# VectorE ends a tile before it makes the next tile's targets: an order inside one step of a graph and expert layer

## The chip, the cores and the metric

One core of one Trainium2 chip runs the whole kernel. The metric is device time in microseconds (us), median of the runs.

## The reference, cut to what matters

```python
x = x + gnn(layernorm(x), W, bias, src, dst, edge_weight)      # 12500 nodes x 256, 212500 edges
x = x + ffn(layernorm(x), gamma, beta, Wr, br, W1, b1, W2, b2) # 8 experts, the best two of each node

def gnn(x, W, bias, row, col, val):
    h = x @ W
    return segment_sum(h[col] * val[:, None], row) + bias      # rows are sorted
def ffn(x, ...):
    xn = (x - mean) * rsqrt(var + 1e-5) * gamma + beta
    logits = xn @ Wr + br; w = softmax of the top two
    y = sum over e of w[e] * (gelu(xn @ W1[e] + b1[e]) @ W2[e] + b2[e])
```

## The kernel before, in words

**Before the main stage** (up to about 870 us) the kernel sorts the edges by node into *units* of 1024 edges (128 partitions x 8) in DRAM, writes the table `h` = layernorm(x) @ W, and splits the weights into a high and a low fp16 part. There are 208 units.

**The main stage** walks over NT = 98 tiles of 128 nodes. It is a loop of 109 *steps* that each engine writes out for itself, and the engines meet only at semaphores. A tile needs three or four units, and one of these *visits* is, on TensorE, 16 matmuls: gathered rows (`stage`) against a 0/weight matrix, the *target*. A unit whose edges belong to two tiles is visited twice. There are 350 visits.

- **GpSimd** (L804) gathers a unit with 8 indirect DMAs into one of RU = 4 buffers. It may start on unit u when the last visit of unit u - 4 is done (SyncE tells it, L686), and tells TensorE of a finished unit from the middle of the next one (L803).
- **TensorE**, step t: `chunks(t)` (L1898 to L1910), the visits of tile t, each waiting for its gathered unit and its target; with i = t - 4, `hidden(i)` (L1959), the first layer of one expert for a *set* of four tiles; `expert(i - 1)` (L1979), the second layer of the expert before, three quarters of it; `transposes(t)` (L1924), which need the normalised tile; the last quarter of the expert; in each eighth step `b2_terms(c)` (L1997), the biases of a new set; `logits(t)` (L1931).
- **ScalarE**: the transposed tile (L962), the gelus (L977, L979), loads and stores.
- **VectorE**, step t, in one stream that runs strictly in order: `rest(t)`, the targets of tile t that did not fit into `ahead`; `ahead(t + 1)`, the targets of the next tile; `ranks(t - 1)`; `epilogue(t)` (L1491 to L1479: two residual adds out of PSUM, statistics, a Newton root, normalisation), which waits until `chunks(t)` is done (`s_agg`); `slots(t - 1)`; `h_low(i)` (L1543); `add_expert(i - 1)` (L1561), which adds the expert's four quarters to the output; `add_b2` (L1553) in each eighth step; the tile's low part and its two best experts (`x_low`, `top2`, `choose`).

A target is made by L1423, L1426 and twice L1434. The ring of targets has TR = 8 places, so that a target may be written when the visit eight before it is done; `ahead` takes min(8, all) visits of a tile, and with three or four visits that is all of them, so that `rest` is empty. Each of `rest` and `ahead` reads three bounds from SBUF into registers first (L1441).

Of 98 tiles, those with t mod 8 in 0 to 3 (and the last four) go through all experts, as *sets* c = 0 to 12 of four tiles; the others are routed to their two experts after the main stage. Set c meets its first expert in step t = 8c + 4. There `b2_terms(c)` overwrites the PSUM banks which held the results of the last expert of set c - 1, so it waits for `add_expert` of that expert:

```python
def b2_terms(c):                                            # TensorE
    pe.wait_ge(s_wT, c + 1)
    for q in range(SB):
        if q % 2 == 0:
            reached(pe, s_yadd, SB * (quad_b2(c) - 1) + q + 2)
        nc.tensor.matmul(half_bank(q), wT[:, :], b2_t[:, q, :], start=True, stop=True).then_inc(s_y, 1)
```

In every other step `expert(i - 1)` waits for the `add_expert` of the step before. Set 0 has nothing to wait for, and set 12 comes in step 100, when no targets are left; 11 steps (t = 12, 20, ..., 92) have both this wait and an `ahead`.

**After the main stage** the routed rows are read, sent through their experts and added to the output.

Of the kernel before, what the change touches and what calls it, by code (L numbers as in the profile page):

```python
# [5 lines left out]
def gnn_moe_layer_kernel(  # L6
# [58 lines left out]
    NT = -(-N // P)  # L65
# [58 lines left out]
    with ctx:  # L124
# [424 lines left out]
        def reached(eng, s, value, gate=True):  # L549

            if isinstance(value, int):
                if value > 0:
                    eng.wait_ge(s, value)
                return
            eng.wait_ge(s, value)
            if gate:
                eng.sem_inc(s_gate, 1)
# [517 lines left out]
        def _(dve):  # L1075
# [341 lines left out]
            def target_rows(u, t, off):  # L1417
                i = u + off
                at = (u % RL) * WORDS
                listed_f = listed[:, :, :].rearrange("p u w -> p (u w)")  # L1420
                listed_h = listed_f.bitcast(fp16)
                reached(dve, s_list, 16 * (u + 1), gate=False)
                nc.vector.tensor_scalar(rel[:, :], listed_f[:, ds(at + RUN, RUN)], tile_no[:, ds(t, 1)], None,  # L1423
                                        ALU.subtract).then_inc(s_rel, 1)
                reached(dve, s_rel, i + 1, gate=False)
                nc.vector.tensor_tensor(  # L1426
                    equal[:, :, :, :], pair_no[:, :, :].unsqueeze(1).to_broadcast([P, RUN // 2, P, 2]),
                    rel[:, :].rearrange("p (j e) -> p j e", e=2).unsqueeze(2).to_broadcast([P, RUN // 2, P, 2]),
                    ALU.is_equal).then_inc(s_eq, 1)
                reached(dve, s_eq, i + 1, gate=False)  # L1430
                reached(dve, s_summed, i + 1, gate=False)
                for part in range(2):
                    two = listed_h[:, ds(2 * at + (4 + part) * RUN, RUN)].rearrange("p (j e) -> p j e", e=2)
                    made = nc.vector.tensor_tensor(  # L1434
                        target[:, ds((i % TR) * TGT + part * (TGT // 2), TGT // 2)].rearrange(
                            "p (j s e) -> p j s e", j=RUN // 2, e=2),
                        equal[:, :, :, :], two.unsqueeze(2).to_broadcast([P, RUN // 2, P, 2]), ALU.mult)
                made.then_inc(s_tgt, 1)

            def table(t, b, least, biggest):  # L1440
                return dve.value_load(t[0:1, ds(b, 1)], min_val=least, max_val=biggest)  # L1441

            def ahead(t):
                first = table(lo_i, t, 0, NU)
                end = table(ahead_i, t, 1, NU + 1)
                off = table(off_i, t, 0, 2 * NT)
                with dve.Fori(first, end) as u:
                    target_rows(u, t, off)

            def rest(t):  # L1450
                first = table(ahead_i, t, 1, NU + 1)
                end = table(end_i, t, 1, NU + 1)
                off = table(off_i, t, 0, 2 * NT)
                with dve.If(first < end):
                    with dve.Fori(first, end) as u:
                        target_rows(u, t, off)

            def normalise(out_ap, in_ap, s, base, twice=False):
                nc.vector.bn_stats(stats[0][:, :], in_ap).then_inc(s, 1)
                reached(dve, s, base + 1)  # L1460
                nc.vector.bn_aggr(mv[:, :], stats[0][:, :]).then_inc(s, 1)
                reached(dve, s, base + 2, gate=False)
                if twice:
                    nc.vector.tensor_scalar(ve[:, :], mv[:, 1:2], 1.0 + EPS, EPS * EPS, ALU.mult, ALU.add).then_inc(s, 1)
                else:
                    nc.vector.tensor_scalar(ve[:, :], mv[:, 1:2], EPS, None, ALU.add).then_inc(s, 1)
                reached(dve, s, base + 3, gate=False)
                nc.vector.tensor_scalar(rs[:, :].bitcast(i32), ve[:, :].bitcast(i32), -0.5, float(0x5F3759DF),
                                        ALU.mult, ALU.add).then_inc(s, 1)
                nc.vector.tensor_scalar(vh[:, :], ve[:, :], -0.5, None, ALU.mult).then_inc(s, 1)  # L1470
                for k in range(3):
                    reached(dve, s, base + 5 + 2 * k, gate=False)
                    nc.vector.scalar_tensor_tensor(rq[:, :], rs[:, :], rs[:, 0:1], vh[:, :], ALU.mult,
                                                   ALU.mult).then_inc(s, 1)
                    reached(dve, s, base + 6 + 2 * k, gate=False)
                    nc.vector.scalar_tensor_tensor(rs[:, :], rq[:, :], 1.5, rs[:, :], ALU.add,
                                                   ALU.mult).then_inc(s, 1)
                reached(dve, s, base + OWN, gate=False)
                return nc.vector.tensor_scalar(out_ap, in_ap, mv[:, 0:1], rs[:, 0:1], ALU.subtract, ALU.mult)  # L1479

            def epilogue(t):
                dense = t in set_of
                c, q = set_of.get(t, (0, 0))
                rows = acc[:, c % 2, q, :] if dense else accr[:, t % 2, :]
                dve.wait_ge(s_agg, t + 1)
                dve.wait_ge(s_xl[t % 2], 16 * (t // 2 + 1))
                if dense and c >= 2:
                    dve.wait_ge(s_ost, 16 * c)
                if not dense:
                    reached(dve, s_xst[t % 2], 16 * len([r for r in routed if r < t and r % 2 == t % 2]))  # L1490
                nc.vector.tensor_tensor(rows, xt[t % 2][:, :], psA[:, 0:D], ALU.add).then_inc(s_own3, 1)  # L1491
                dve.wait_ge(s_own3, OWN3 * t + 1)
                nc.vector.tensor_tensor(rows, rows, psA[:, D:2 * D], ALU.add).then_inc(s_x1, 1)
                dve.wait_ge(s_x1, t + 1)
                reached(dve, s_tr, t - 1)
                reached(dve, s_zst[t % 2], 16 * len([r for r in routed if r < t and r % 2 == t % 2]))
                normalise(zb[t % 2][:, :], rows, s_own3, OWN3 * t + 1, twice=True).then_inc(s_z, 1)
# [138 lines left out]
            def clear_rows():  # L1636
                dve.wait_ge(s_agg, NT)
                nc.vector.memset(b2_z, 0.0).then_inc(s_rest, 1)

            def b2_rows():  # L1640
                dve.wait_ge(s_b2f, 32)
                dve.wait_ge(s_rest, 1)
                route(nc.vector.tensor_scalar(b2_f[0:33, :], b2_f[0:33, :], WSCALE, None, ALU.mult))
                route(nc.vector.tensor_copy(b2_h[0:33, :], b2_f[0:33, :]))
                nc.vector.tensor_copy(b2_z[0:1, :], b2_h[0:1, :])
                nc.vector.tensor_tensor(b2_z[32:33, :], b2_f[32:33, :], b2_h[32:33, :], ALU.subtract).then_inc(s_rest, 1)

            def step(t):
                i = t - SB
                if t == NT:  # L1650
                    clear_rows()
                if t == NT + 2:
                    b2_rows()
                if t < NT:
                    rest(t)
                if t + 1 < NT:
                    ahead(t + 1)
                if t - 1 in place_of:
                    ranks(t - 1)
                if t < NT:  # L1660
                    epilogue(t)
                if t - 1 in place_of:
                    slots(t - 1)
                    if t - 1 == LAST:
                        blocks_table()
                if 0 <= i < NEX:
                    h_low(i)
                if 1 <= i <= NEX:
                    add_expert(i - 1)
                if 0 <= i < NEX and i % NE == 0:  # L1670
                    add_b2(i // NE)
                if t < NT:
                    if t not in place_of:
                        x_low(t)
                    top2(t)
                    if t in place_of:
                        choose(t)
                    elif set_of[t][1] == SB - 1:
                        differences(set_of[t][0])
                        finalise(set_of[t][0])  # L1680
                    if t == LAST + 2:
                        routed_weights()
# [18 lines left out]
            for t in range(NEX + SB + 1):  # L1701
                step(t)
# [415 lines left out]
```

## Time and profile before

| | us |
|---|---|
| median of 3 runs | 3658.74 (3657.12 to 3661.15) |
| the profiled execution's own time | 3664.54 |
| its span in the trace | 3662.8 |
| TensorE busy, of the span | 3171.6 |
| VectorE busy | 2474.8 |
| GpSimd busy | 2402.3 |
| ScalarE busy | 1338.9 |

In the rows below "PE" is TensorE's matmuls, "PEld" its weight loads, "DVE" VectorE, "ACT" ScalarE, "POOL" GpSimd, "SP" SyncE; a letter q behind a name is the engine's sequencer. L12 is line 12 of the kernel. What stands in square brackets, or behind "idle before", is the idle time of the engine ahead of the instruction and what ended it. "issue" is time in which the engine waited for nothing that the profile shows: here mostly register work.

### The profile page before, as it was taken

What the parts mean: (1) busy time and instruction counts of PE and PEld (TensorE: products, weight loads), DVE (VectorE), ACT (ScalarE), POOL (GpSimd) and SP (SyncE); (2) the same over time, 40 slices, a digit from 0 to 9 for tenths busy, and PEclk for the clock granted to TensorE, in tenths of its full rate; (3) what the DMA queues carried; (4) which work ended last, traced back from release to release, by engine and by line L of the source; (5) the groups of instructions that cost most, each with busy time, mean ns of one, the idle gap of its engine ahead of it and who ended that gap; (6) DMA issues with size and microseconds to landing.
All of it is one profiled execution on the core that took longest, in us unless ns stands there. A gap on an engine that the chain in (4) does not pass through costs nothing. (4 is left out here: it accounts for less than half of the span.)

```text
span 3662.8 us, 77968 instructions
## 1 busy us (share of the span) xinstructions
PE 3171.6 (87%) x21468; PEld 2091.0 (57%) x21468; DVE 2474.8 (68%) x6355; ACT 1338.9 (37%) x2814; POOL 2402.3 (66%) x2251
## 2 busy tenths in 40 slices
PE   6679776752699999999989898999999999999997
PEld 3445454441365656565656565665656565568886
DVE  9599655552567777776767677677777677745664
ACT  1363676750123232322222222222222232445664
POOL 1151288887777777777777767677777677674554
PEclk9899898885799999999999999999999999999998
DMA  4342111002434333343434333334333344454554
GB/s 150 101 133 72 31 25 31 24 16 60 113 109 116 111 112 108 102 117 104 117 102 117 102 109 111 108 106 121 103 112 110 107 112 115 138 156 86 91 90 63
DMA packets 258290, 358.36 MB, mean 98 GB/s; under 512 B 86661, under 2 KB 199370, under 8 KB 257994
## 3 DMA queue, kind: packets, MB, share of 16 engines
q0 software_dynamic: 108032, 247.79, 26.0%
q1 hardware_dynamic: 106968, 64.44, 6.6%
q10 hardware_dynamic: 42996, 42.43, 3.7%
q8 instruction: 158, 2.59, 0.3%
q14 instruction: 136, 1.11, 0.1%
HBM read 290.79 MB, written 63.57 MB: 97 GB/s over the span
## 5 line engine op out<-in xcount | busy, mean ns | idle before, releaser
L804 POOL DMA_INDIRECT area<-h_table,listed x1664 | 1675.0, 1007 | 636.9 <-issue 487.8
L1905 PE MATMUL twin<-area 128*128 x2800 | 953.2, 388 | 93.4 <-POOLq L803 66.5
L1907 PE MATMUL twin<-area 128*128 x2800 | 776.2, 277 | 0.0
L977 ACT ACTIVATE area<-twin,b_t 128x512 f32<-128x512 f32 x208 | 142.9, 687 | 1206.1 <-PE twin L1959 707.7
L1905 PEld LDWEIGHTS twin<-area 128*128 x2800 | 278.0, 99 | 462.0 <-issue 195.4
L1434 DVE TENSOR_TENSOR area<-area,listed 128x1024 f16 x700 | 453.1, 688 | 114.5 <-DVE area L1426 106.9
L772 POOL DMA_INDIRECT edge_list<-area,didx x256 | 326.9, 1277 | 76.3 <-issue 76.3
L1423 DVE TENSOR_SCALAR rel<-listed,tile_no 128x8 f16 x350 | 83.5, 239 | 418.2 <-issue 219.0
L1979 PE MATMUL bank<-w2h,area 128*128 128x256 f16 x1664 | 308.4, 275 | 0.0
L1907 PEld LDWEIGHTS twin<-area 128*128 x2800 | 278.1, 99 | 45.8
L831 POOL DMA_INDIRECT out_dram<-area,put_row x108 | 182.6, 1691 | 170.3 <-DMA out_dram<-area,put_row 85.4
L1543 DVE TENSOR_TENSOR area<-area 128x512 f16<-128x512 f32 x416 | 264.5, 688 | 37.9 <-ACT area L979 37.9
L1979 PE MATMUL twin<-w2h,area 128*128 128x256 f16 x1664 | 289.5, 273 | 0.0
L757 POOL TENSOR_TENSOR area<-area 128x256 f16<-128x256 f32 x98 | 75.6, 778 | 288.9 <-ACT area L866 288.7
L1839 PE MATMUL twin<-area 128*128 128x512 f16 (+1 forms) x448 | 178.3, 402 | 95.7 <-ACT area L913 88.2
L1426 DVE TENSOR_TENSOR area<-pair_no,rel 128x1024 f16<-128x1024 f16 x350 | 242.7, 693 | 12.5 <-DVE rel L1423 0.6
L962 ACT ACTIVATE xT<-bank,bet,gam 128x128 f32<-128x128 f32 x196 | 78.9, 453 | 464.8 <-PE bank L1924 464.8
L1959 PE MATMUL twin<-area,w1h 128*128 128x512 f16 x832 | 248.0, 380 | 0.0
L1959 PE MATMUL bank<-area,w1h 128*128 128x512 f16 x832 | 247.4, 379 | 0.0
L921 ACT ACTIVATE area<-twin 128x512 f16<-128x512 f32 (+1 forms) x448 | 231.3, 567 | 19.8 <-PE twin L1839 18.4
L1979 PE MATMUL bank<-w2l,area 128*128 128x256 f16 x832 | 228.6, 275 | 0.0
L1979 PE MATMUL twin<-w2l,area 128*128 128x256 f16 x832 | 226.8, 273 | 0.0
(381 smaller groups left out, 6192.3 us busy)
## 6 DMA issues: line engine op xcount, KB each, us to landing
area<-h_table,listed POOLq DMA_INDIRECT x1664
area<-in_x_dram SPq DMA_DIRECT2D x194, 128.0 KB, 2.2
area<-zs SPq DMA_DIRECT2D x54, 260.0 KB, 2.8
h_table<-area SPq DMA_DIRECT2D x97, 128.0 KB, 1.7
xt<-in_x_dram ACTq DMA_DIRECT2D x97, 128.0 KB
area<-in_L_ffn_W_dram ACTq DMA_DIRECT2D x16, 512.0 KB, 4.0
out_dram<-area ACTq DMA_DIRECT2D x12, 512.0 KB
out_dram<-area ACTq DMA_DIRECT2D x46, 128.0 KB, 2.8
```

The costliest lines, as they stand in the source:

```text
L772: pool.indirect_dma_start(out=list_v, out_offset=bass.IndirectOffsetOnAxis(ap=didx[B % 4][:, j, r:r + 1], axis=0), in_=record[:, B % 4, j, ...
L804: pool.indirect_dma_start(out=stage[:, (k % RU) * UNIT + 2 * D * c:(k % RU) * UNIT + 2 * D * (c + 1)], out_offset=None, in_=h_table[:, :], ...
L831: pool.indirect_dma_start(out=out, out_offset=bass.IndirectOffsetOnAxis(ap=put_row[:, n % 4, a:a + 1], axis=0), in_=yo[:, n % 2, a, :], in ...
L921: nc.scalar.activation(ohs[:, g % 2, PER * j:PER * j + w, :].rearrange("p c s -> p (c s)"), slot(n)[:, 0:w * P], ACT.Exp, scale=SHARP).the ...
L1426: nc.vector.tensor_tensor(equal[:, :, :, :], pair_no[:, :, :].unsqueeze(1).to_broadcast([P, RUN // 2, P, 2]), rel[:, :].rearrange("p (j e) ...
L1434: made = nc.vector.tensor_tensor(target[:, ds((i % TR) * TGT + part * (TGT // 2), TGT // 2)].rearrange("p (j s e) -> p j s e", j=RUN // 2, ...
L1543: nc.vector.tensor_tensor(hl[:, i % 2, m, :], h32[:, m, :], hh[:, i % 2, m, :], ALU.subtract).then_inc(s_hl, 1)
L1839: nc.tensor.matmul(slot(n)[:, 0:w * P], digits_T[:, g % 2, :], rh[:, PER * j:PER * j + w, :].rearrange("p c s -> p (c s)"), start=True, st ...
L1905: nc.tensor.matmul(psA[:, :], target[:, ds(at, P, 2)], stage[:, ds(rows, 2 * D)], start=False, stop=False)
L1907: last = nc.tensor.matmul(psA[:, 0:D], target[:, ds(at + TGT // 2, P, 2)], stage[:, ds(rows, D)], start=False, stop=False)
L1959: last = nc.tensor.matmul(psH[m][:, :], a, r, start=(k == 0 and n == 0), stop=(k == KD - 1 and n == 2))
L1979: last = nc.tensor.matmul(half_bank(q), a, r[:, e, m, :], start=(m == 0 and n == 0), stop=(m == KH - 1 and n == 2))
```

## The change

In VectorE's step, `ahead(t + 1)` moves from a place in front of `ranks(t - 1)` and `epilogue(t)` to one behind them. It still stands in front of `slots(t - 1)`, `h_low(i)`, `add_expert(i - 1)`, `add_b2` and `top2(t)`. No other engine's program changes.

```diff
                 if t < NT:
                     rest(t)
-                if t + 1 < NT:
-                    ahead(t + 1)
                 if t - 1 in place_of:
                     ranks(t - 1)
                 if t < NT:
                     epilogue(t)
+                if t + 1 < NT:
+                    ahead(t + 1)
                 if t - 1 in place_of:
                     slots(t - 1)
                     if t - 1 == LAST:
```

## Rows read from the trace of the kernel before

**Rows 1.** Windows: busy us (and count) of PE, PEld, DVE, ACT, POOL; PEclk, DMA share, GB/s.

```profile
1100.00:1500.00 400.00, 381.71 (x2437) 239.92 (x2436) 286.77 (x801) 116.52 (x206) 291.80 (x294) 0.99 0.39 111
2700.00:3100.00 400.00, 379.43 (x2411) 238.35 (x2410) 284.10 (x803) 111.46 (x196) 288.42 (x288) 0.99 0.39 111
```

**Rows 2.** Waits, 1000 to 3000 us: who, for whom; total us, times, longest us.

```profile
DVE rel L1423 <- issue: 185.0, 43, 4.7
DVE rel L1423 <- DMA listed<-edge_list: 178.0, 41, 4.8
POOL area L804 <- SPq L686: 125.1, 43, 6.2
...
PE twin L1905 <- POOLq L803: 48.1, 15, 7.2
...
PE bank L1924 <- DVE zb L1479: 25.2, 22, 2.4
...
PE twin L1997 <- DVE area L1561: 8.6, 8, 1.5
```

**Rows 3.** Page, part 5: gathers and targets over the span.

```profile
L804 POOL DMA_INDIRECT area<-h_table,listed x1664 | 1675.0, 1007 | 636.9 <-issue 487.8
L1426 DVE TENSOR_TENSOR area<-pair_no,rel 128x1024 f16<-128x1024 f16 x350 | 242.7, 693 | 12.5 <-DVE rel L1423 0.6
```

**Rows 4.** Timeline of VectorE, step 36: start us, us, instruction.

```profile
1732.21 0.23 DVE L1423 TENSOR_SCALAR rel<-listed,tile_no 128x8 f16 x1 [4.43 <-issue]
...
1742.18 0.41 DVE L1491 TENSOR_TENSOR area<-xt,twin 128x256 f32<-128x256 f32 x1
...
1745.55 0.41 DVE L1479 TENSOR_SCALAR zb<-area,mv,rs 128x256 f32<-128x256 f32 x1
...
1748.32 0.86 DVE L1561 SCALAR_TENSOR_TENSOR area<-twin,wfull,area 128x256 f32<-128x256 f32 x2
```

**Rows 5.** Timeline of TensorE, steps 36 and 37.

```profile
1737.01 0.17 PE L1910 MATMUL twin<-zero_h 1*128 1x1 f16 x1
...
1747.81 0.27 PE L1979 MATMUL bank<-w2h,area 128*128 128x256 f16 x1
1749.33 1.10 PE L1997 MATMUL twin<-b_t,wT 128*128 128x256 f32 x4 [1.25 <-DVE area L1561]
...
1752.09 0.39 PE L1898 MATMUL twin<-bias_hl,one_h 1*128 1x512 f16 x1
...
1762.91 0.17 PE L1910 MATMUL twin<-zero_h 1*128 1x1 f16 x1
...
1786.04 0.17 PE L1910 MATMUL twin<-zero_h 1*128 1x1 f16 x1
```

**Rows 6.** Timelines of both engines: chunks end, epilogue starts, steps 12 and 92.

```profile
1167.31 0.17 PE L1910 MATMUL twin<-zero_h 1*128 1x1 f16 x1
1170.42 0.41 DVE L1491 TENSOR_TENSOR area<-xt,twin 128x256 f32<-128x256 f32 x1
...
3064.43 0.17 PE L1910 MATMUL twin<-zero_h 1*128 1x1 f16 x1
3067.29 0.41 DVE L1491 TENSOR_TENSOR area<-xt,twin 128x256 f32<-128x256 f32 x1
```

**Rows 7.** TensorE around a wait for a gather: its timeline, then windows.

```profile
1323.54 0.38 PE L1905 MATMUL twin<-area 128*128 x1
...
1323.86 0.38 PE L1905 MATMUL twin<-area 128*128 x1
...
1327.44 0.61 PE L1905 MATMUL twin<-area 128*128 x1 [3.09 <-POOLq L803]
...
1331.90 0.63 PE L1905 MATMUL twin<-area 128*128 x1
...
1320.00:1326.50 6.50, 3.92 (x24) 2.05 (x22) 4.18 (x8) 0.00 (x0) 4.78 (x6) 1.00 0.38 108
1326.50:1333.00 6.50, 5.56 (x18) 2.55 (x19) 4.58 (x10) 0.00 (x0) 4.87 (x6) 0.51 0.35 101
```

## The prediction, made before the changed kernel was run

> **What bounds the kernel now.** First the windows. In the main stage TensorE is busy 382 of 400 us early and 379 late, VectorE 287 and 284, GpSimd 292 and 288 [rows 1]. TensorE looks like the bound, the other two like 72%. That is misleading for both. GpSimd issues 1664 gathers of 1.007 us, and "issue" idles it 488 us between them [rows 3]: about 1.3 us for each, 10.4 us for a unit of eight, 2170 us for 208 units, in a stage of 98 tiles that lasts some 2290 us (about 894 to 3183 us, 23.4 us a tile). VectorE idles 363 us of 2000 in front of L1423, 84 times 4.3 us [rows 2]. The view gives this to "issue" and to the listing DMA, but it is always the same 4.3 to 4.4 us: the six register loads of `rest` and `ahead`. So VectorE has some 17.0 + 4.3 us of work and loads in 23.4 to 23.8 us, and small gaps besides. Three engines are nearly full, and what counts is who waits for whom.
>
> Next the waits. TensorE waits 48 us for gathers (15 times), 25 us for the normalised tile (22 times, at most 2.4 us), and 9 us at L1997 for `add_expert` [rows 2]. GpSimd waits 125 us for a free buffer [rows 2]: where tiles have four visits it is ahead of TensorE, limited by its ring of four.
>
> Last the timelines of step 36, which has `b2_terms` [rows 4, 5]. I count from C, the end of `chunks(t)`: 1737.18. VectorE made four targets from 1732.21 to 1742.18 (10.0 us), so its epilogue started at C + 5.0, a *lag* of 5.0 us. The epilogue took 3.8 us (1742.18 to 1745.96), and the first pair of `add_expert` ended at 1749.18, which is 7.0 us after the epilogue's start. TensorE had finished the expert at 1748.08 and waited 1.25 us until 1749.33 with the biases. Then 2.8 us to the next `chunks`, 1752.09. In the step after it, which has no such wait, C to C was 23.1 us (1762.91 to 1786.04).
>
> **The change, part by part.** Nothing is added or removed; 97 calls of `ahead` move past `ranks` and `epilogue`, with their three register loads. No DMA is issued by VectorE and no queue of SyncE or GpSimd is passed. What moves is (a) the epilogue, earlier; (b) the targets, later; (c) everything behind `ahead` (`slots`, `h_low`, `add_expert`, `top2`), relative to C.
>
> *Length of what moves.* Four targets are 10.0 us [rows 4]; 57 tiles have four, 40 have three (7.5 us) and one two: 350 in all [rows 3]. The six loads are 4.43 us [rows 4], three of them 2.2. Bounds for three loads: 0, if all go on behind the epilogue's last operations, and 4.4, if they cost what six cost now. I take 1.9: the first can start while L1479 (0.41 us) still runs. So `add_expert` comes 11.9 us later behind the epilogue's start.
>
> *(a) The epilogue* starts at C instead of C + lag. Gained: the 25 us that TensorE waits for the tile [rows 2]. But those waits stand mostly in stretches of three-visit tiles, where gathers follow each other without a break and TensorE meets a gather wait a step later, so the time is taken there. I count 9 us as gained, with ends 0 and 25.
>
> *(b) The targets.* The first is ready at C + 3.8 + 1.9 + 2.5 = C + 8.2, the fourth at C + 15.8. TensorE comes for them 14.9 us after C in step 36 (C to 1752.09), about 12 in steps without biases, and uses one in 2.6 us or more. First and fourth are some 4 us early. Nothing, as long as VectorE starts the epilogue less than 4 us after C.
>
> *VectorE's own circle.* Now it cannot work ahead of C. From the epilogue's start: 3.7 + 1.9 + 10.0, then 0.4 (`slots`), 2.4 (`h_low`, 1745.96 to 1748.32), 1.6 (`add_expert`), some 1.4 for `top2` and `choose`, and 2.1 for the loads of `rest`: 23.5 us, against TensorE's 23.1 [rows 5]. Almost equal: the lag may grow by 0.4 us a step in a run of routed tiles, and stays under 2. It costs nothing but in the next part.
>
> *(c) In the eleven steps with `b2_terms`* TensorE has nothing to do between the expert's end, C + 10.9, and `add_expert`. After: C + 7.0 + 11.9 + 0.15 = C + 19.1, a wait of 8.2 us, where before it was 1.25 (C + 12.15). The difference is 11.9 minus the old lag: 6.9 us in step 36. The lag was 2.9 in the first of the eleven and 2.7 in the last [rows 6] (there 1.0 less to pay, since TensorE was not waiting); over all eleven it runs from 0 to 7.5 with mean 4.2, which gives 7.1 on average. VectorE will come to these steps about 0.4 us late, behind `finalise` of the step before. So 7.5 x 11 = 83 us. In all other steps `add_expert` has a whole step of room, so its delay costs nothing; `top2` (logits copy) and the weights of a new set are needed at the next C + 0 to C + 9 and end about C + 22, one microsecond before.
>
> *The clock.* A wait of 8 us has a price of its own. When TensorE waited 3.09 us for a gather, the granted clock fell from 1.00 to 0.51 in the following stretch, that is from 2.4 to 1.2 GHz, and eight pairs of matmuls were spaced 0.64 us instead of 0.32: 5.3 us for a visit where 2.8 is usual [rows 7], so 2.5 us lost. I take that once for each of the eleven waits, which are longer, with ends 0 and twice: 27 us, 0 to 55.
>
> The Trainium skill ("TensorE: Matmul & The Clock Gate", HAM oscillation) has this as a rule against waits between bursts of matmuls: the clock drops in the wait and the next burst starts slow. It also counts the loss as half of the throttled time, which for the 6.5 us of rows 7 would be 3.2 us a wait, 36 in all, and a sum of 110. The trace agrees with the direction; for the size I keep the spacing of the pairs.
>
> *Does the rest of the machine absorb it?* A later TensorE frees buffers later. GpSimd is waiting for room in the four-visit stretches where all but one of these steps lie, so it can't use the wait to run ahead: its ring is full. Nothing absorbed; the other end is all 48 us of gather waits [rows 2].
>
> *Sum:* + 83 + 27 - 9 = + 101 us. The profiled execution, 3664.5, becomes 3766; it stands 5.8 above the median, 3658.7, which becomes 3760. What comes after the main stage moves as a whole.
>
> **The rivals.**
> *A: the clock holds.* The waits cost 83 - 9 = 74: 3733. For: biases and logits run before the next `chunks`. Against: rows 7 after a third of the wait.
> *B: gathers absorb.* During each wait GpSimd gets ahead, and later gather waits (48 us) vanish with some of the slow clocks behind them: 101 - 48 = + 53, 3712. For: GpSimd is as full as TensorE. Against: the 125 us for room.
> *C: VectorE sets the pace.* Its circle of 23.5 us is longer than I think (loads 2.2 and semaphore gaps), the lag passes 4 us, and TensorE waits for targets. At 0.5 us more in each of the 57 four-visit steps: + 28, 3788.
> *D: faster.* The normalised tile was what held TensorE, and its 25 us come back whole. This decides if a step with biases costs less than 25 / 11 = 2.3 us more. Then about 3658.7 - 15 = 3644. Against: it would need `add_expert` within 14.4 us of C, and 11.9 + 7.0 is 18.9 before anything else.
> *E: the change does nothing*, because VectorE never got to `ahead` before C anyway. Rows 4 and 5 say otherwise: two of four targets were made before C.
>
> **How the numbers follow.** Forecast 0.62, A 0.12, B 0.11, C 0.11, D 0.02, E 0.02. The predicted time is that of the first, 3760. The range reaches from B to beyond C, with the upper end of the clock partly in it: 3708 to 3798. About 0.2% (7 us) can be told from no change in this kernel. Faster 0.03, same 0.03, slower 0.94.
>
> **What would show it.** In the profile after: L1491 starts within 0.5 us of L1910 in most steps; the wait of L1997 for L1561 is about 8 us and comes eleven times, some 90 us in place of 9; L1924's wait for L1479 is gone; the granted clock falls near each of the eleven; gather waits are about as before. Wrong would be: gather waits near 0 (B); long waits of L1905 for L1434 (C); VectorE with idle time at L1491 only in a few steps and a lag that grows (C); eleven waits with no fall of the clock (A).

## The result, and the profile after

| | before | after |
|---|---|---|
| median, us | 3659.94 (4 runs, 3657.12 to 3664.60) | 3757.47 (4 runs, 3755.99 to 3769.84) |
| profiled execution, own time / span | 3664.54 / 3662.8 | 3757.72 / 3756.0 |
| ratio | | 1.0274 (95%: 1.0257 to 1.0292) |

The change costs 97.5 us; the forecast was + 101 to 3760. First the waits of the changed kernel, 1000 to 3080 us (a stretch a little longer than in [rows 2], since the stage now takes longer; it holds ten of the eleven steps with new biases):

```profile
POOL area L804 <- SPq L686: 230.6, 54, 18.7
...
DVE rel L1423 <- issue: 153.5, 84, 2.3
...
DVE area L1491 <- PE twin L1910: 111.9, 26, 9.2
...
PE twin L1997 <- DVE area L1561: 87.9, 10, 10.1
...
PE twin L1905 <- POOLq L803: 54.2, 12, 7.3
...
PE bank L1940 <- DVE cum L1582: 6.9, 8, 1.4
```

The wait of the biases for `add_expert` went from 8.6 to 87.9 us: ten times 8.8. The wait of L1924 for the normalised tile (25.2 us in [rows 2]) has no line any more. VectorE now idles at its epilogue in 26 steps of this stretch (L1491 for L1910, 112 us), where before it started the epilogue late in 88 of 98 tiles. Three register loads stand before L1423, 153.5 / 84 = 1.8 us, where six took 4.3. Gather waits are 54.2 us in 12 against 50.8 us in 16 in the same stretch of before. GpSimd waits 231 us for room instead of 125: it does not run ahead while TensorE waits, because its ring is full.

Next one of the eleven steps, t = 52, to be set beside [rows 4, 5]. TensorE:

```profile
2171.93 0.17 PE L1910 MATMUL twin<-zero_h 1*128 1x1 f16 x1
...
2182.72 0.27 PE L1979 MATMUL bank<-w2h,area 128*128 128x256 f16 x1
2191.78 2.05 PE L1997 MATMUL twin<-b_t,wT 128*128 128x256 f32 x4 [8.79 <-DVE area L1561]
2193.62 1.82 PE L1997 MATMUL bank<-b_t,wT 128*128 128x256 f32 x4
2195.68 0.61 PE L1931 MATMUL bank<-wr_t,xT 128*128 128x8 f32 x4
2196.23 0.39 PE L1898 MATMUL twin<-bias_hl,one_h 1*128 1x512 f16 x1
...
2207.05 0.17 PE L1910 MATMUL twin<-zero_h 1*128 1x1 f16 x1
```

VectorE in the same step:

```profile
2172.53 0.42 DVE L1491 TENSOR_TENSOR area<-xt,twin 128x256 f32<-128x256 f32 x1 [1.99 <-PE twin L1910]
...
2175.94 0.41 DVE L1479 TENSOR_SCALAR zb<-area,mv,rs 128x256 f32<-128x256 f32 x1
2178.17 0.25 DVE L1423 TENSOR_SCALAR rel<-listed,tile_no 128x8 f16 x1 [1.81 <-issue]
...
2187.15 1.29 DVE L1434 TENSOR_TENSOR area<-area,listed 128x1024 f16 x2 [0.32 <-DVE area L1426]
2188.36 2.49 DVE L1543 TENSOR_TENSOR area<-area 128x512 f16<-128x512 f32 x4
2190.77 0.87 DVE L1561 SCALAR_TENSOR_TENSOR area<-twin,wfull,area 128x256 f32<-128x256 f32 x2
```

From C (2172.10) the epilogue starts at + 0.43, the targets end at + 16.3, the first pair of `add_expert` at + 19.5, the biases start at + 19.7. The eight bias matmuls take 3.7 us from first start to last end instead of 2.0, and from the first of them to the next `chunks` it is 4.45 us instead of 2.76. The windows of this step show why: the granted clock is 0.66 between 2187 and 2197, the stretch that holds the wait's end and the biases, and 1.00 again in `chunks`. The last line is a window that ends 0.8 us before the biases start: its 0.93 says that the clock had already fallen while TensorE waited.

```profile
2172.00:2187.00 15.00, 11.00 (x76) 7.33 (x76) 10.72 (x28) 6.13 (x11) 9.57 (x10) 1.00 0.44 124
2187.00:2197.00 10.00, 5.22 (x18) 3.74 (x19) 7.35 (x18) 0.00 (x0) 0.00 (x0) 0.66 0.15 52
2197.00:2207.00 10.00, 10.00 (x63) 5.86 (x60) 0.74 (x5) 0.00 (x0) 5.27 (x6) 1.00 0.22 59
...
2172.00:2191.00 19.00, 11.00 (x76) 7.33 (x76) 14.57 (x35) 6.13 (x11) 9.57 (x10) 0.93 0.35 98
```

**Where the time went, step by step.** The L1910 of a step to the L1910 of the next is one tile. I sorted these 97 differences of both traces: "bias" is the eleven steps t = 12 to 92, "next" the step after each, "gather" eleven steps (from tile 4 on) whose next `chunks` took over 13.5 us for a gather wait, "others" the rest. Sums in us:

| steps | before | after | difference |
|---|---|---|---|
| bias, 11 | 283.3 | 389.4 | + 106.2 |
| next, 11 | 252.9 | 251.9 | - 1.0 |
| gather, 11 | 344.3 | 334.8 | - 9.4 |
| others, 64 | 1408.5 | 1404.9 | - 3.5 |

The loss is in the eleven steps and nowhere else: 35.4 us where 25.8 were. All others together gain 14 us.

### The profile page after: what moved, and what is told of

It is laid out like the page before. It is cut to its first block, busy times and chain, and to the rows that moved or that the text cites. A ratio compares the mean times of both kernels' runs of the same rounds, so it can differ in the third digit from the quotient of the medians.

```text
span 3756.0 us, 77968 instructions
## 1 busy us (share of the span) xinstructions
PE 3192.6 (85%) x21468; PEld 2108.4 (56%) x21468; DVE 2483.8 (66%) x6355; ACT 1340.5 (36%) x2814; POOL 2380.5 (63%) x2251
## 4 chain that ended last, share of the span: by engine, by line
PE 25%; DVE 14%; POOL 14%; issue 12%; DMA 6%; DVEq 4%; ACT 1%; POOLq 0%; SPq 0%; ACTq 0%
POOL area L804 12%; PE twin L1905 7%; DMA out_dram<-area,put_row 5%; PE twin L1907 4%; PE twin L1979 3%; PE twin L1959 3%; PE bank L1959 3%; DVE area L1426 3%; PE bank L1979 2%; DVE area L1543 2%; DVEq L1441 2%; POOL out_dram L831 2%; DVE area L1561 1%; DVE area L1434 1%; DVE rel L1423 1%
## 5 line engine op out<-in xcount | busy, mean ns | idle before, releaser
L804 POOL DMA_INDIRECT area<-h_table,listed x1664 | 1651.5, 993 | 748.8 <-issue 486.7
L1905 PE MATMUL twin<-area 128*128 x2800 | 963.1, 391 | 107.8 <-POOLq L803 77.7
L1905 PEld LDWEIGHTS twin<-area 128*128 x2800 | 279.6, 100 | 481.2 <-issue 219.4
L1434 DVE TENSOR_TENSOR area<-area,listed 128x1024 f16 x700 | 453.2, 689 | 115.2 <-DVE area L1426 114.2
L1979 PE MATMUL bank<-w2h,area 128*128 128x256 f16 x1664 | 304.7, 273 | 0.0
L1979 PE MATMUL twin<-w2h,area 128*128 128x256 f16 x1664 | 289.5, 273 | 0.0
L1543 DVE TENSOR_TENSOR area<-area 128x512 f16<-128x512 f32 x416 | 264.3, 690 | 29.9 <-ACT area L979 29.9
L1839 PE MATMUL twin<-area 128*128 128x512 f16 (+1 forms) x448 | 178.4, 402 | 95.6 <-ACT area L913 88.4
L1979 PE MATMUL twin<-w2l,area 128*128 128x256 f16 x832 | 226.8, 273 | 0.0
L1979 PE MATMUL bank<-w2l,area 128*128 128x256 f16 x832 | 226.8, 273 | 0.0
L1423 DVE TENSOR_SCALAR rel<-listed,tile_no 128x8 f16 x350 | 80.8, 231 | 177.5 <-issue 177.1
```

The costliest lines, as they stand in the source:

```text
L804: pool.indirect_dma_start(out=stage[:, (k % RU) * UNIT + 2 * D * c:(k % RU) * UNIT + 2 * D * (c + 1)], out_offset=None, in_=h_table[:, :], ...
L1434: made = nc.vector.tensor_tensor(target[:, ds((i % TR) * TGT + part * (TGT // 2), TGT // 2)].rearrange("p (j s e) -> p j s e", j=RUN // 2, ...
L1543: nc.vector.tensor_tensor(hl[:, i % 2, m, :], h32[:, m, :], hh[:, i % 2, m, :], ALU.subtract).then_inc(s_hl, 1)
L1839: nc.tensor.matmul(slot(n)[:, 0:w * P], digits_T[:, g % 2, :], rh[:, PER * j:PER * j + w, :].rearrange("p c s -> p (c s)"), start=True, st ...
L1905: nc.tensor.matmul(psA[:, :], target[:, ds(at, P, 2)], stage[:, ds(rows, 2 * D)], start=False, stop=False)
L1979: last = nc.tensor.matmul(half_bank(q), a, r[:, e, m, :], start=(m == 0 and n == 0), stop=(m == KH - 1 and n == 2))
```

## The experiments

The theory: the loss is the late `add_expert` in eleven steps, with its slow clock; everywhere else the new order gains a little, and gathers take most of what is gained. The rivals: VectorE can no longer work ahead and sets the pace in every step; the clock costs nothing; gathers hide it. Eight kernels were run, in two groups of four. Their ratios are to the kernel before on the same chip (3663.67 us in the first group, 3658.70 in the second). The changed kernel was measured apart from both, beside a kernel before of 3659.94; so where a kernel is compared with it, the distances of both from their own kernel before are meant, or the sums of the steps.

### Only the eleven steps, and all but the eleven

`e2_only_eleven`, the order of before with one exception:

```diff
+                new_set = 1 <= i and i % NE == 0
-                if t + 1 < NT:
+                if t + 1 < NT and not new_set:
                     ahead(t + 1)
...
                     epilogue(t)
+                if t + 1 < NT and new_set:
+                    ahead(t + 1)
```

> The order of before, with the targets behind the epilogue in the eleven steps with new biases alone. Theory: all of the loss is there: + 9.6 us a step, 106 us, and the 14 us that the other steps gain are missing: 3660 + 106 = 3766. Rival (loss in all steps): a part in proportion to the steps, + 10 to + 30, 3670 to 3690.

Measured: 3763.23, ratio 1.0274 (1.0257 to 1.0291), the same ratio as that of the whole change. The eleven steps cost 113 us more than before, the others 11 less. So moving 11 of 97 calls gives the whole loss.

`e1_add_first`, the changed order, but in the eleven steps the targets come behind `add_expert`:

```diff
-                if t + 1 < NT:
+                if t + 1 < NT and not new_set:
                     ahead(t + 1)
...
                     add_expert(i - 1)
+                if t + 1 < NT and new_set:
+                    ahead(t + 1)
```

> The changed order, except that in the eleven steps with new biases the targets of the next tile come behind add_expert. Theory (the loss is the wait of L1997 for add_expert in eleven steps, with its slow clock): that wait, 88 us of ten in the changed kernel, falls under 15 us; in its place TensorE waits about 2 us in each of the eleven for the first target of the next tile (L1905 for L1434), since it is ready at C + 11.9 + 1.9 + 2.5 = C + 16.3 and wanted at C + 14.2. A step costs 27.1 us instead of 35.2: 3757 - 88 = 3669. Rival (VectorE cannot work ahead of C any more and sets the pace in all steps): the time stays within 20 us of 3757. Rival (the wait is taken up elsewhere, in gather waits): 3700 to 3740.

Measured: 3688.59, ratio 1.0071 (1.0054 to 1.0088), 24.9 us above its kernel before instead of 97.5: 73 us of the loss are gone, 15 less than I expected. In the sums of the eleven steps 69 are gone. Its waits, 1000 to 3080 us, and TensorE in step 52 (three lines were added to the file, so L1905 is L1908 here and L1997 is L2000):

```profile
PE twin L1908 <- POOLq L803: 50.0, 11, 7.3
...
PE twin L1908 <- DVE area L1434: 24.2, 12, 2.9
...
PEld bank L2000 <- DVE area L1561: 5.0, 10, 0.5
```

```profile
2151.86 0.38 PE L1901 MATMUL twin<-bias_hl,one_h 1*128 1x512 f16 x1
...
2155.10 0.60 PE L1908 MATMUL twin<-area 128*128 x1 [2.85 <-DVE area L1434]
...
2168.54 0.17 PE L1913 MATMUL twin<-zero_h 1*128 1x1 f16 x1
```

The wait at the biases is gone, and the new one, for the first target, is 2.4 us on average, near the forecast 2. But the `chunks` after it take 15.0 us in most of the eleven (14.8 to 16.9), against 11.0 without a wait: 2.4 of wait and 1.5 to 1.8 more in nine steps, 3.0 more in the other two, 1.9 on average. The windows of `e1_add_first` show the clock at 0.57 behind the wait of step 52:

```profile
2155.50:2162.00 6.50, 6.50 (x25) 3.25 (x24) 5.46 (x11) 0.00 (x0) 0.72 (x1) 0.57 0.01 1
2162.00:2168.70 6.70, 6.70 (x44) 3.91 (x43) 2.73 (x14) 0.00 (x0) 5.13 (x6) 1.00 0.37 99
```

I had counted the wait and forgotten its clock, which costs four fifths as much. The Trainium skill ("TensorE: Matmul & The Clock Gate", "Why this matters for your kernels") warns of idle gaps between bursts of matmuls, since the next burst then runs slow. The trace agrees in direction, with 2.85 us of wait and a clock of 0.57 behind it. The page means longer gaps than these: here the clock fell to half in all eleven steps, during waits of 2.2 to 2.9 us or within 1 us of their end.

### What the clock costs

`e3_keep_warm`, the changed kernel with matmuls that nobody reads in front of the biases; nothing is left out:

```diff
+                if 1 <= i < NEX and i % NE == 0 and t + 1 < NT:
+                    pe.wait_ge(s_hh, (i + 1) * KH)
+                    for n in range(36):
+                        nc.tensor.matmul(psH[n % KH][:, :], w1h[:, 0, 0, 0:P], xTh[:, (i // NE) % 2, 0, :],
+                                         start=True, stop=True)
                 if 0 <= i < NEX and i % NE == 0:
                     b2_terms(i // NE)
```

> The changed kernel, with 36 matmuls of 512 columns that nobody reads in front of the biases in the eleven steps (7.8 us at full clock, into banks that ScalarE has read), so that TensorE is busy in most of the wait. It leaves out nothing. Theory: VectorE's lateness stays, the clock stays at 2.4 GHz, and biases and logits take 2.8 us again instead of 4.4: - 1.7 x 11 = - 18 us, with step 36's slow visit - 20: 3737. My forecast's price of the clock (2.5 each) would give 3730. Rival (the clock costs nothing, the 2 us are the biases' own waits for VectorE): 3757, or more, if the additional matmuls end after add_expert.

Measured: 3733.97, ratio 1.0203 (1.0185 to 1.0220). It is 70.3 us above its kernel before instead of 97.5, so 27 us are gone by that count; the plain medians differ by 23.5. Windows of step 52, and its biases:

```profile
2166.00:2175.00 9.00, 7.94 (x39) 3.46 (x36) 8.29 (x17) 0.00 (x0) 1.19 (x2) 1.00 0.26 80
2175.00:2180.00 5.00, 5.00 (x27) 3.48 (x28) 3.44 (x15) 0.00 (x0) 0.00 (x0) 1.00 0.32 108
```

```profile
2174.98 1.10 PE L1997 MATMUL twin<-b_t,wT 128*128 128x256 f32 x4 [1.06 <-DVE area L1561]
```

The clock stays at 1.00, in all eleven steps, and the four matmuls take 1.10 us, as before the change. The biases still start at C + 19.7, in step 52 and on average over the eleven: VectorE is as late as it was. The eleven steps are 21.9 us shorter in sum, 2.0 us each. That is the price of the clock. What is left, 389.4 - 21.9 - 283.3 = 84.2 us or 7.65 a step, is VectorE's lateness alone.

### Is VectorE's circle the bound?

`e4_fewer_loads` is the changed kernel, `e5_before_fewer_loads` the kernel before, both with one register load in `rest(t)` instead of three:

```diff
                 with dve.Fori(first, end) as u:
                     target_rows(u, t, off)
+                return end, off
 
-            def rest(t):
-                first = table(ahead_i, t, 1, NU + 1)
+            def rest(t, first, off):
                 end = table(end_i, t, 1, NU + 1)
-                off = table(off_i, t, 0, 2 * NT)
...
-                    rest(t)
+                    rest(t, *have)
```

`have` is what `ahead(t)` returned one step before.

> The changed kernel, with two of the three register loads of rest(t) taken from ahead(t) instead of read again: 1.2 us less of VectorE's circle in every step. Theory (VectorE waits for TensorE at the epilogue in most steps, so its circle is not the bound): only the lag at the eleven steps (0.5 us) and TensorE's short waits for choose (7 us) go: - 5 to - 12, 3745 to 3752. Rival (VectorE's circle is the bound): - 1.2 us in each of 90 steps, - 60 to - 110, about 3670.

> The order of before, with two of the three register loads of rest(t) taken over from ahead(t): VectorE 1.2 us shorter in every step. Theory (in the order of before VectorE is 3 to 7 us late with the epilogue; eleven steps wait some 0.9 us less for add_expert, the late transposes, 35 us in all, mostly go, but most of that is given back in waits for gathers): - 8 to - 15 us, about 3648 against 3660. Rival (VectorE's circle bounds the kernel before): - 1.2 in 90 steps less what gathers take, - 40 or more.

Measured: 3760.12, ratio 1.0266 (1.0241 to 1.0291), and 3659.59, ratio 1.0002 (0.9993 to 1.0011). Neither differs from the kernel that it was made from by more than its spread, though VectorE has 1.2 us less in each step (in the second, the idle time in front of L1423 fell from 4.3 to 3.1 us). In the first, the epilogue now starts within 0.5 us of the end of `chunks` in 95 of 98 steps, where it did in 36 in the changed kernel, and nothing is gained by it. VectorE's circle is not the bound, in either order. Both expectations were for a gain, 5 to 12 us in the first and 8 to 15 in the second, and both are misses; the first has a spread of 9 us about its median, so a small gain could hide in it, while the second is sharp (11 runs). The sums say where it went:

| difference in us | bias, 11 | next, 11 | gather, 11 | others, 64 |
|---|---|---|---|---|
| fewer loads, changed order, against the changed kernel | + 2.0 | - 0.2 | + 10.6 | - 8.2 |
| fewer loads, order of before, against the kernel before | - 6.3 | - 0.5 | + 14.8 | - 15.6 |

And the waits of `e5_before_fewer_loads` (beside 48.1 and 25.2 us in [rows 2]):

```profile
PE twin L1905 <- POOLq L803: 77.1, 17, 7.7
...
PE bank L1924 <- DVE zb L1478: 2.5, 3, 1.2
```

The late transposes are gone, 23 us of them, and gather waits have grown by 26 (from 50.8 us in the same stretch of before). TensorE gets faster in the steps between and waits longer for the next gather. I read this as GpSimd setting the pace in those stretches, with its 10.4 us a unit; no kernel with a faster gather was run to show it.

### The biases out of the way

`e6_biases_later` keeps the changed order and makes the biases of a new set one step later, when `add_expert` is long done; `e8_before_biases_later` is the same in the order of before; `e7_biases_later_fewer_loads` is the first with the fewer loads too. The first two parts of the diff are TensorE's loop, the last two VectorE's step.

```diff
                 if t - 1 in place_of:
                     ranks(t - 1)
+                if 1 <= i <= NEX and i % NE == 1:
+                    b2_terms(i // NE)
...
-                if 0 <= i < NEX and i % NE == 0:
-                    b2_terms(i // NE)
...
                 if t < NT:
                     epilogue(t)
+                if 1 <= i <= NEX and i % NE == 1:
+                    add_b2(i // NE)
...
-                if 0 <= i < NEX and i % NE == 0:
-                    add_b2(i // NE)
```

> The changed order, with the biases of a new set one step later: TensorE makes b2_terms(c) behind chunks(t + 1) instead of at the end of step t, VectorE adds them behind epilogue(t + 1) in front of the targets. So nothing waits for the late add_expert. Theory: the eleven pairs of steps fall from 35.2 + 23.2 to some 23.1 + 25.2 us: - 109 us, 3649; against the kernel before (25.8 + 23.3 in such a pair) and with the 14 us of the other steps - 10 to - 20. Rival (the targets' move costs in all steps, the biases only show it): over 3700. Rival (gathers take what is gained): 3655 to 3665.

> The order of before, with the biases one step later. Theory: the eleven steps lose their wait (- 0.9 each) and their slower pair, but VectorE, 5 us late, adds the biases only at C + 10.3 of the next step, where TensorE wants the banks at C + 7.3: + 3 each. Sum near 0 or a small loss: 3655 to 3685, worse than the changed order with the biases later by 10 to 30. Rival (the order does not matter once the biases are out of the way): as that one, within 5 us.

> The kernel with the biases one step later, and the fewer register loads as well. Theory: VectorE is not the bound there, and what TensorE gains is given back in waits for gathers: within 6 us of the kernel with the biases later alone. Rival (VectorE's circle is the bound once the biases are out of the way): 20 to 60 us less.

| kernel | median, us | ratio to its kernel before | bias + next, 22 steps, us |
|---|---|---|---|
| before | 3658.70 | 1 | 536.2 |
| changed (beside 3659.94) | 3757.47 | 1.0274 | 641.3 |
| e6_biases_later | 3652.59 | 0.9986 (0.9977 to 0.9995) | 534.6 |
| e7_biases_later_fewer_loads | 3646.80 | 0.9969 (0.9957 to 0.9980) | 535.1 |
| e8_before_biases_later | 3688.97 | 1.0082 (1.0068 to 1.0096) | 575.9 |

With the biases out of its way the changed order is 6 us faster than the kernel before, less than the 10 to 20 that I expected, and the 22 steps cost no more than before: all of the loss hung on this one wait. The waits of `e6_biases_later`, in which L1997 does not occur:

```profile
DVE area L1491 <- PE twin L1910: 129.8, 30, 11.2
...
PE twin L1905 <- POOLq L803: 67.6, 14, 7.2
```

In the order of before the same edit costs 30 us, a little more than the 25 that I gave as its end. VectorE comes some 5 us late to the step after the biases and adds them late, and the next expert's second layer waits for the banks, ten times in this stretch. Here too a slow clock comes on top: in step 53 the wait is 2.57 us, and for some 3 us behind it the matmuls of L1979 are spaced 0.64 us instead of 0.33.

```profile
PE bank L1924 <- DVE zb L1479: 26.3, 16, 4.0
PE twin L1979 <- DVE area L1553: 24.1, 10, 3.5
```

So the order does matter; which one is better depends on what stands right behind the targets. `e7_biases_later_fewer_loads` is 5.8 us below its model, just within the 6 that I expected, and beats both kernels, by 0.3% and by about 3%. The two traces differ by only 2.4 us, so what the fewer loads give here is small and not located.

## Why the prediction was right, point by point

- **The length of what moves.** Forecast 10.0 us of targets and 1.9 us of loads: 11.9. Step 52 after: from L1479's end (2176.35) to L1543's start (2188.36), 12.0.
- **The wait for `add_expert`.** Forecast C + 19.1, with 0.4 us of lag on top, a wait of 8.2 us and 7.5 us more a step, 83 in all. Measured: C + 19.7, 8.8 us, 7.65 a step, 84 in all (`e3_keep_warm`, where the clock stands still).
- **The clock.** Forecast 2.5 us in each, 27 in all. Measured 2.0, 22. The size came from a visit of sixteen matmuls at half clock [rows 7], but that is not what ran at half clock: the fall came in the wait, biases and logits took 1.7 us more in step 52, and in ten of eleven steps `chunks` started at full clock and took 11.0 us. In the eleventh they took 13.1. So the size came out near by luck: it was taken from other work than what slowed down.
- **The earlier epilogue.** Forecast 9 of the 25 us of late transposes. Measured 14, of which 9 in steps with gather waits. That gains between gathers are taken back at the next gather was an argument then; the two kernels with fewer loads show it (- 8 and + 11, - 16 and + 15).
- **Targets early enough.** TensorE waits 0.5 us for L1434 in the whole stretch. As forecast.
- **VectorE's circle.** I said the lag grows by 0.4 us a step and stays under 2. In four-visit tiles it grows by about that (0.3, 0.8, 1.3 us), but in the first tile with three visits it mostly jumps by 1 to 1.8 us. It reaches 3.3 us in step 40 and, near the end of the stage, 6.4 us in step 95. So one of the signs failed: L1491 starts within 0.5 us of the end of `chunks` in 36 of 98 steps, not in most. It cost little, since the targets were still early enough and the lag at the eleven steps is 0.6 us on average, close to my 0.4. One small price I did not name: TensorE waits 6.9 us, eight times, for `choose` of the tile before (L1940 for L1582).
- **The rivals.** A (the clock holds, 3733) fell by the windows, and `e3_keep_warm`, which makes it hold, gives 3734. B (gathers absorb) fell: room waits doubled, gather waits stayed. C (VectorE's pace) fell by `e4_fewer_loads`, and by the 0.5 us of waits for L1434, though a part of its sign, the growing lag, was there. D and E fell with the result.

Between the two profiled executions the change costs 93 us (3664.5 to 3757.7), and the forecast was 101: the clock was 5 us too dear and the gain 5 us too small, the lateness 1 us too short. The medians, 97.5 apart, are closer to the forecast than the traces are; that is spread of the runs, not a better sum. The 3757.5 beside a forecast of 3760 is partly luck; the sum itself was 8 us too high.

What stays open: why the `chunks` behind the wait of biases met half clock in one step of the changed kernel, in three of eleven in `e4_fewer_loads` (14.1, 14.0 and 12.6 us instead of 11.0), and in six of eleven in `e2_only_eleven` (12.5 to 14.1 us), behind waits of nearly the same length. I did not try it.

## What to carry to other kernels

When an engine that runs in order gets a block of work moved forward or back, list everything behind the block that another engine waits for, and look for the one step in many where that wait has no slack: here 11 of 97, and they held the whole loss. A wait of TensorE has to be priced with the slow clock behind it, which here added a quarter to a wait of 8.8 us and four fifths to one of 2.4. And before counting a gain on one engine, ask whether a second one, here GpSimd with its gathers and a ring of four, takes it back a step later.

## What was not expected of the hardware

The wait for the first target in `e1_add_first`, 2.4 us on average, was followed by 1.5 us or more of loss in half clock every time, while the wait of 1.25 us at the biases in the kernel before [rows 5] left none: `chunks` behind it took 11.0 us, as without a wait. In `e8_before_biases_later` nine of the eleven steps have waits of 2.15 to 3.55 us in front of L1979, and the clock fell to half in or just behind eight of them; one of the two of 2.15 us left it at full. And half clock inside a wait costs nothing: in the eleven steps of the changed kernel the trace has the clock at half for 95.6 us, 50.1 of them inside the waits for `add_expert`, and `e3_keep_warm`, which has none of it, is 21.9 us shorter there, close to half of the 45.5 us outside them.
